# A one-core kernel of patch mixing and spatial attention: fewer warm-up products, another order of the halves and the gate

### Which function is being tuned?

```
# x: (16, 32, 32, 32) fp32
# part 0: 4x4 patches of 8x8 pixels; the 32*16 (channel, patch) pairs are mixed by a 512x512 matrix
out = einsum('oi,nikj->nokj', g_weight, xf) ; cen = out + x
# part 1: for shift 1 and 3, four directions d: product of the two opposite differences
#   (cen[p] - cen[p+d]) * (cen[p] - cen[p-d]) ; the minimum over the four directions
att = max(min_shift1, min_shift3) + mean(min_shift1, min_shift3)
g   = depthwise 3x3 (att, dw_weight) ; g = 1x1 (g, pw_weight)
result = cen * sigmoid(g) + cen
```

### What does the change do?

The warm-up products before strip 3 (one) and strip 5 (five) are gone. Behind step 4's difference TensorE now waits for `att_ready` of both halves of step 4, then issues two warm-up products into the first of the two banks of that difference, and goes on to strip 5. Function `gate` is split: `sigmoid(i)` is the first half, `gate(i)` the move to the stage. On ScalarE, unit 1's sigmoid stays behind the copy (4, 1), its move goes behind the copy (4, 2) and step 3's first bend. Unit 2's gate goes from behind the copy (5, 5) to behind (5, 7). The second bend of step 3 stands before the copy (4, 3), behind unit 1's move; step 4's first bend stands behind the copy (5, 4), the second before (5, 6). The differences 3 and 4 are moved behind the copy (4, 3). VectorE's finishes are placed apart: in steps 3 and 4 the first is before m2 and the second before x2, in step 5 the first is before x2 and the second before m4.

```diff
-    DIFFERENCES_AFTER = {(2, 6): [0], (3, 1): [1], (3, 6): [2], (4, 4): [3, 4]}
+    DIFFERENCES_AFTER = {(2, 6): [0], (3, 1): [1], (3, 6): [2], (4, 3): [3, 4]}
     DIFFERENCES_BEFORE_STRIP = {1: [2], 3: [3, 4]}
-    GATE_AFTER = {(3, 4): 0, (4, 1): 1, (5, 5): 2}
-    BEND_AFTER = {(3, 2): (2, 0), (3, 3): (2, 1), (4, 2): (3, 0), (4, 3): (3, 1), (5, 3): (4, 0), (5, 4): (4, 1)}
+    SIGMOID_AFTER = {(3, 4): 0, (4, 1): 1, (5, 7): 2}
+    GATE_AFTER = {(3, 4): 0, (4, 2): 1, (5, 7): 2}
+    BEND_AFTER = {(3, 2): 2, (4, 2): 3, (5, 4): 4}
+    BEND_BEFORE = {(3, 4): 2, (4, 3): 3, (5, 6): 4}
+    FINISH_BEFORE = {3: [("m", 2), ("x", 2)], 4: [("m", 2), ("x", 2)], 5: [("x", 2), ("m", 4)]}
-    WARM_BEFORE_STRIP = {3: 1, 5: 5}
+    WARM_AFTER_STEP = {4: 2}
...
+            def sigmoid(i):
+                act.wait_ge(convolved, UNITS[i][-1] + 1)
+                nc.scalar.activation(unit_conv(i), unit_conv(i), ACT.Sigmoid).then_inc(sigmoid_ready, 1)
             def gate(i):
-                at = unit_conv(i)
-                act.wait_ge(convolved, UNITS[i][-1] + 1)
-                nc.scalar.activation(at, at, ACT.Sigmoid).then_inc(sigmoid_ready, 1)
-                if i >= POOL_UNITS:
-                    return
                 act.wait_ge(sigmoid_ready, i + 1)
...
+                    if (t, j) in BEND_BEFORE:
+                        bend(BEND_BEFORE[t, j], 1)
                     copy_ahead(j, t)
                     if (t, j) in BEND_AFTER:
-                        bend(*BEND_AFTER[t, j])
+                        bend(BEND_AFTER[t, j], 0)
...
+                    if (t, j) in SIGMOID_AFTER:
+                        sigmoid(SIGMOID_AFTER[t, j])
                     if (t, j) in GATE_AFTER:
                         gate(GATE_AFTER[t, j])
...
                 if t - 1 in BENT:
-                    order += [("finish", 0), ("finish", 1)]
+                    for b, what in enumerate(FINISH_BEFORE[t]):
+                        order.insert(order.index(what), ("finish", b))
...
-                warm(WARM_BEFORE_STRIP.get(s, 0), at)
...
                 if s in STEP_BEFORE_STRIP:
-                    step(STEP_BEFORE_STRIP[s])
+                    t = STEP_BEFORE_STRIP[s]
+                    step(t)
+                    if t in WARM_AFTER_STEP:
+                        pe.wait_ge(att_ready, n_att(t))
+                        warm(WARM_AFTER_STEP[t], step_px(t, 0))
                 convolve(s)
```

More of the change, by code:

```diff
@@ L548, in gate @@
                     act.wait_ge(stored[STAGE_OF[i]], 16 * STAGE_OF[:i].count(STAGE_OF[i]))
-                nc.scalar.activation(staged(i), unit_px(at), ACT.Copy, bias=1.0).then_inc(gate_ready, 1)
+                nc.scalar.activation(staged(i), unit_px(unit_conv(i)), ACT.Copy, bias=1.0).then_inc(gate_ready, 1)
             move_mixed(0)
@@ L570, in _ @@
             for i in range(len(GATE_AFTER), len(UNITS)):
-                gate(i)
+                sigmoid(i)
         @block.vector
@@ L630, in _ @@
             for t in range(T):
-                order = [("m", 0), ("m", 1), ("x", 1), ("m", 2)]
+                order = [("m", 0), ("m", 1), ("x", 1), ("m", 2), ("x", 2), ("m", 3), ("x", 3), ("m", 4), ("m", 5),
+                         ("x", 5), ("m", 6), ("x", 6), ("m", 7), ("x", 7)]
                 if t - 1 in BENT:
-                    order += [("finish", 0), ("finish", 1)]
-                order += [("x", 2), ("m", 3), ("x", 3), ("m", 4), ("m", 5), ("x", 5), ("m", 6), ("x", 6), ("m", 7), ("x", 7)]
+                    for b, what in enumerate(FINISH_BEFORE[t]):
+                        order.insert(order.index(what), ("finish", b))
                 for what, j in order:
```

### What did one profiled run look like?

One profiled execution on the slowest core, in us unless ns is written; L12 is line 12 of the kernel. 1 busy time (PEld: TensorE's weight loads), 2 busy tenths in 40 slices (PEclk: granted clock), 3 DMA queues, 4 the chain that ended last, 5 costly groups with the idle time before them and its releaser, 6 DMA issues.

```text
span 107.7 us, 2334 instructions
## 1 busy us (share of the span) xinstructions
PE 88.5 (82%) x928; PEld 40.5 (38%) x928; DVE 89.4 (83%) x129; ACT 56.6 (53%) x96; POOL 79.5 (74%) x74
## 2 busy tenths in 40 slices
PE   5996999999999194979986599981979944999980
PEld 3195875565656040423222133431113402332330
DVE  6124699999999999999999999999999759995241
ACT  3102653647648637459649854938803578045230
POOL 6400899999999999999999999999953008890000
PEclk9999999999999999999999999998599999589999
DMA  3999100000000299600079620019980029843222
GB/s 43 379 294 408 63 6 0 6 0 6 0 3 6 51 167 216 190 0 0 0 155 278 188 99 5 0 23 225 269 272 27 3 44 232 263 138 145 94 101 97
DMA packets 5722, 12.11 MB, mean 112 GB/s; under 512 B 816, under 2 KB 1616, under 8 KB 5584
## 3 DMA queue, kind: packets, MB, share of 16 engines
q1 hardware_dynamic: 5424, 11.31, 36.8%
q10 hardware_dynamic: 288, 0.66, 1.6%
HBM read 3.18 MB, written 2.10 MB: 49 GB/s over the span
## 4 chain that ended last, share of the span: by engine, by line
POOL 36%; PE 19%; DVE 16%; DMA 15%; SPq 4%; ACT 4%; issue 3%
POOL u L219 35%; PE acc L775 7%; DMA early<-in_g_weight_dram 7%; DVE slots L606 6%; PE acc L676 6%; DVE m L617 6%; DMA early<-att 4%; SPq L424 4%; DMA early<-in_first_dram 4%; PE slots L742 3%; PE slots L775 2%; DVE m L603 2%; ACT slots L523 1%; DVE att L623 1%; POOL early L459 1%
## 5 line engine op out<-in xcount | busy, mean ns | idle before, releaser
L219 POOL TENSOR_TENSOR u<-cen 128x1056 f32<-128x1056 f32 (+9 forms) x38 | 65.0, 1742 | 9.6 <-DVE u L219 6.8
L523 ACT ACTIVATE slots<-u 128x1024 f32<-128x1024 f32 (+2 forms) x48 | 34.9, 743 | 27.6 <-POOL u L219 11.8
L606 DVE TENSOR_TENSOR slots<-slots,u 128x1024 f32<-128x1024 f32 (+2 forms) x36 | 31.2, 867 | 1.1 <-ACT slots L523 1.1
L617 DVE TENSOR_TENSOR m<-slots,m 128x1024 f32<-128x1024 f32 (+2 forms) x33 | 29.7, 900 | 1.0
L701 PE MATMUL acc<-early 128*32 128x256 f32 (+1 forms) x512 | 24.8, 353 | 1.2 <-DMA early<-in_x_dram 1.0
L775 PE MATMUL acc<-early,wc 128*32 128x512 f32 x168 | 19.5, 607 | 1.9 <-ACT u L530 1.1
L701 PEld LDWEIGHTS acc<-early 128*32 128x32 f32 x512 | 15.8, 110 | 10.1 <-DMA early<-in_x_dram 1.3
L676 PE MATMUL acc<-eye 128*128 128x512 f32 x16 | 12.1, 912 | 6.9 <-ACT early L549 3.0
L728 PE MATMUL acc<-cen,eye 128*128 128x512 f32 (+1 forms) x16 | 8.4, 607 | 5.2 <-ACT cen L509 2.3
L775 PEld LDWEIGHTS acc<-early,wc 128*32 128x32 f32 x168 | 5.1, 112 | 16.6 <-issue 13.0
L603 DVE TENSOR_TENSOR m<-slots,u 128x1024 f32<-128x1024 f32 (+2 forms) x12 | 10.3, 858 | 0.0
(11 more groups left out here) (41 smaller groups left out, 57.9 us busy)
## 6 DMA issues: line engine op xcount, KB each, us to landing
early<-att SPq DMA_DIRECT2D x28, 204.0 KB, 3.6
early<-in_x_dram SPq DMA_DIRECT2D x1, 1024.0 KB, 5.6
out_dram<-early SPq DMA_DIRECT2D x2, 512.0 KB, 3.7
early<-eye SPq DMA_DIRECT2D x1, 816.0 KB, 7.1
early<-in_g_weight_dram SPq DMA_DIRECT2D x1, 768.0 KB, 7.8
out_dram<-early SPq DMA_DIRECT2D x3, 256.0 KB, 2.1
early<-in_first_dram ACTq DMA_DIRECT2D x2, 320.0 KB, 5.0
early<-in_first_dram SPq DMA_DIRECT2D x2, 320.0 KB, 4.7
```

What stands on the lines that cost most here:

```text
L219: return eng.tensor_tensor(u[j][:, r0 - base:r1 - base, g], cen[:, PAD + r0:PAD + r1, g, left:left + wide], cen[:, PAD + r0 - dy:PAD + r1 ...
L523: nc.scalar.activation(slot_px(j, t), ahead(j, t), ACT.Copy).then_inc(u_copied, 1)
L606: nc.vector.tensor_tensor(slot_px(j, t), slot_px(j, t), here(j, t), ALU.mult).then_inc(multiplied, 1)
L617: nc.vector.tensor_tensor(dst, slot(j, t), m[:, 0:n], ALU.max).then_inc(compared, 1)
```

### How long did it take before?

| what | value |
|---|---|
| median of 3 runs | 109.58 us (108.83 to 110.04) |
| profiled execution, its own time | 109.51 us |
| its span, first to last instruction | 107.7 us |
| mean granted TensorE clock | 0.968 |
| busy share PE / DVE / ACT / POOL | 82% / 83% / 53% / 74% |
| chain that ended last | POOL 36%, PE 19%, DVE 16%, DMA 15% |

### What happened to the run time?

Run time went down by 3.2%.

The changed kernel took **106.07 us** at the median of 4 runs (105.98 to 106.47). The kernel before took 109.81 us beside it (108.83 to 110.14 in 4 runs). The ratio is 0.968, with a 95% interval of 0.961 to 0.975. The forecast was 106.5 us, in a range of 105.5 to 108.1. The profiled execution took 105.98 us, its span 104.1 us.

A forecast was written before the change was run, and what follows sets the result against it. Five warm-up products before strip 5 were taken to hold the path, with strips 5 and 6's windows next. From 109.51 us, 3.36 less gives 106.15; with 0.3 for the clock, 106.5 us, range 105.5 to 108.1.

The forecast's parts named there:

- Steps 3 and 4 cost nothing: Strip 3 starts at 75.95, not 77.00; strip 4 ends by 83.1, before step 4's difference can start at 83.63.
- the cover of 0.5 us: Margin between strip 4's worst-case end, 83.1, and 83.63, when VectorE lets step 4's difference start.
- one low stretch of 3.4 us: Worst case at strip 3: TensorE at the 1.2 GHz clock for 3.4 us, adding 1.7 us.
- the rival that ends slower: Low clock through strips 3 and 4 starts step 4's difference 2.9 us later; 111.0 us, chance 0.08.
- The five products held the path; the windows are next: Before strip 5: products hold the path almost four microseconds; without them strip 5 starts with its window at 92.85.
- ScalarE's and VectorE's order: Step 5: VectorE loses its 1.03 us stall; ScalarE's gate_ready comes 0.7 us later, under cover of the window.
- The copies for strips 7 and 8: Their copied window is ready in time: VectorE's copies end at 97.5, GpSimd's at 97.8.
- The clock term: Possible low clock on strips 5 and 6 from two short TensorE pauses; taken as 0.3 us, bounds nothing to 1.4.
- the sum: TensorE ends at 101.25, not 104.61: 3.36 us less, giving 106.15 us without the clock term.
- The argument for it: Strips 5 and 6: new pauses, 1.9 and 1.7 us, are shorter than the 2.28 us that kept the clock.
- The bound of one stretch: Strips 5 and 6: at most one whole 3.4 us low stretch, costing 1.4 us after strip 5's wait.

The follow-up runs named there:

- e10: Changed kernel with the one warm-up product before strip 3 put back; 106.40 us, kernel before 109.53 us beside it.
- e2: Kernel before, old order and product before strip 3 kept, with two products behind step 4's difference replacing the five before strip 5; 106.97 us.
- e7: Changed kernel with five warm-up products behind step 4's difference in place of two; 107.05 us.
- e5: Changed kernel's new ScalarE and VectorE order with the old products, one before strip 3 and five before strip 5; 110.25 us, kernel before 109.26 us.
- e9: Changed kernel with two of the four window DMAs left out for each of strips 5 and 6, output there incomplete; 105.41 us.
- e1: Changed kernel again with no edit, as reference; 106.59 us, kernel before 109.84 us beside it.
- e4: Changed kernel with four products behind step 4's difference in place of two, waiting for the first half of the attention alone; 106.74 us.
- e3: Changed kernel without its two warm-up products, so with none at all; 107.83 us.
- e6: Kernel before with only the five products before strip 5 taken out; 108.22 us, kernel before 109.26 us beside it.
- e11: Changed kernel with three products before strip 3 and five behind step 4's difference, waiting for the first half alone; 106.23 us in a repeat.
- e12: Changed kernel with half the window DMAs of strips 5 and 6 left out and GpSimd's unit 2 product cut to one row; 104.52 us.

### Why was the prediction right, step by step?

**Steps 3 and 4 cost nothing.** Right in the size: step 4's difference started 17.85 us behind the mark, 17.87 before. The windows came sooner as worked out (strip 3 at 10.13 us from the mark in place of 11.16), and the single product before strip 3 held nothing (e10). But the cover of 0.5 us was thinner than I wrote. I took one low stretch of 3.4 us as the worst. In the traces of e2 and e7 the low clock lasted 6.9 us there, and with the new order (e7) the difference was 0.50 us late. So the mechanism of the rival that ends slower does occur, with a delay of 0.50 us where the rival had 2.9. The rows of the changed kernel show one stretch only, from 76.7 to 80.1:

```profile
76.00:77.00 1.00, 1.00 (x16) 0.36 (x12) 1.00 (x1) 0.95 (x1) 1.00 (x2) 0.83 0.83 266
80.00:81.00 1.00, 1.00 (x12) 0.31 (x8) 1.00 (x2) 0.15 (x1) 0.00 (x0) 0.96 0.01 4
```

**The five products held the path; the windows are next.** Right. Strip 5 was to start 27.01 us behind the mark (92.85 - 65.84) and started at 27.06. e2 shows that the products give nearly all of the gain without the order, e7 against e5 that the place counts for more than the number, e5 that the order gives none without the products, e9 that the windows bind now.

**ScalarE's and VectorE's order.** Right that it only moves cover. VectorE lost its stall of 1.03 us and the end of TensorE did not move by it (e2). The value of the order is at most the 0.4 us between the medians of e1 and e2, and these are not clear of noise.

**The copies for strips 7 and 8.** This term was mis-sized, behind cover. I had VectorE's nine copies end 31.7 us behind the mark; they ended at 33.1 (94.02 + 4.44 = 98.46), because the first of them took 1.80 us. The rows of the changed kernel, of single instructions:

```profile
93.44 2.23 POOL L369 TENSOR_TENSOR early<-early,cen 128x1024 f32<-128x1024 f32 x1
...
94.02 1.80 DVE L668 COPY early<-att 32x272 f32<-32x272 f32 x1
...
95.83 0.34 DVE L668 COPY early<-att 32x272 f32<-32x272 f32 x1
```

Ending step 5 a microsecond sooner (94.02 - 65.36 = 28.66 us from the mark, 95.62 - 65.84 = 29.78 before) set VectorE's copy beside GpSimd's product, which the kernel before had just missed. Strip 8 needs these copies at about 99.7, so 1.2 us of cover were left, and the time did not move.

**The clock term.** That 3.13 us were measured where the sum with this term had 3.06 is luck. In the profiled execution the clock was high from 88 us on, so the term was nothing there. What is missing to the 3.36 us is elsewhere: strip 6 started 0.11 us later than in the sum (30.24 and 30.13 from the mark), and the strips from there on took 2.78 + 2.62 = 5.40 us where the sum had 5.28. In other executions the term was more than nothing, as the clocks of the runs vary (0.965 to 1.0), but what it is worth at the median no run shows. The argument for it does not stand either. I went by the length of single pauses: 2.28 us kept the clock, 2.51 lost it, so the new ones should keep it. In the pause of 2.51 us TensorE had stopped at 72.36 and the clock fell at 74.56, after 2.2 us, which is less than the 2.28 that kept it. The runs have 3.28 us that kept it (e1) and 2.02 us that lost it (e4). The bound of one stretch was too low as well (e3). What can be said is what the runs give: with two products 106.59, with none 107.83. The rule of the Trainium skill that I cited, to keep idle gaps below about 3 us (TensorE: Matmul & The Clock Gate, section Why this matters for your kernels), is borne out by neither of the two.

### What carries over to other kernels?

Filler work ahead of a wait costs its full length once what it waits beside is ready. Compare its end with the landing of the data it stands in front of, and place it where the engine would stand still. Taking it out altogether gives part of the gain back through the clock (e3, e6), so keep an amount that ends before the data is there. Filling more of the pauses than two products do brought nothing that could be told (e4, e11). When an engine's work moves earlier, look at what runs on the other engines in the place to which it moves.

### What did the runs show of the hardware?

**VectorE's copy is held by GpSimd.** A copy of 32x272 fp32 from SBUF to SBUF took 0.29 us by itself and 1.80 us when it started 0.58 us into a GpSimd product of 2.23 us; it ended 0.15 us after that product. With the product cut to 0.44 us and over before the copy began it was 0.29 again (e12). Beside GpSimd's copies of 32x136, about 0.3 us each, VectorE's took at most 0.34. The Trainium skill has this (SBUF — State Buffer, section Who interferes with whom): a VectorE copy in its two-port mode and a GpSimd operation exclude each other for a whole instruction. The trace agrees as to the wait of the copy; in which mode the copy ran no row shows.

**The low clock can last twice as long.** It stayed at the 1.2 GHz level for 6.8 us in e3 and for 6.9 us in e2, against 3.4 us in the changed kernel. TensorE was busy for the last 4.3 us of it in e3 (from 92.82) and for the last 5.7 us in e2 (from 77.15).

**The kernel before spread more than the changed one.** Its 29 runs beside e1 lay between 107.51 and 111.99 us at mean clocks from 0.937 to 0.984, those above 111 us all at 0.938. The six of the changed kernel lay within 0.9 us. A likely part of it, argued and not shown: the five products run on the path at whatever clock is granted, so every low stretch on them counts. It is not the whole, since runs at 0.984 took from 109.01 to 110.25 us and one at 0.982 took 107.51.
